# A fused attention and recurrence kernel: two PSUM banks by turns for the second and third tile's maxima, and low weight parts from PSUM copies

**Profiler page.** The page is one execution under the profiler, slowest core; times in us unless marked ns, Lnnn a source line. Parts: engine busy times, 40 slices in busy tenths (PEclk is TensorE's granted clock), DMA queues, the critical chain, the costliest instruction groups (busy, mean ns, idle before and its releaser), DMA issues.

```text
span 626.8 us, 25401 instructions; the slowest of 8 cores (624.8 to 626.8 us)
## 1 busy us (share of the span) xinstructions
PE 547.8 (87%) x10325; PEld 465.3 (74%) x10325; DVE 508.2 (81%) x1834; ACT 451.3 (72%) x1187; POOL 367.8 (59%) x404
## 2 busy tenths in 40 slices
PE   0688466899999999999999999999988899999993
PEld 0465144688777878887887778778878899999993
DVE  2796489688888888888888888888866798888885
ACT  1699265888888888888888888888886344544542
POOL 7266355888887888788788878887885000000000
PEclk9999665899999999999999999999999999999997
DMA  6900000000000000000000000000000121111111
GB/s 138 247 9 3 0 1 0 3 3 2 4 3 2 3 4 3 3 3 3 3 3 4 3 2 3 3 3 3 2 3 4 27 57 35 28 32 34 30 27 28
DMA packets 12809, 11.99 MB, mean 19 GB/s; under 512 B 2705, under 2 KB 12690, under 8 KB 12690
## 3 DMA queue, kind: packets, MB, share of 16 engines
q1 hardware_dynamic: 12258, 10.33, 7.3%
q10 hardware_dynamic: 432, 0.02, 0.0%
HBM read 6.15 MB, written 4.19 MB: 16 GB/s over the span
## 4 chain that ended last, share of the span: by engine, by line
POOL 43%; PE 26%; issue 14%; DVE 8%; ACT 6%; POOLq 0%; DVEq 0%; ACTq 0%
POOL probs_lo L355 38%; PE bank L1126 10%; PE bank L1163 6%; PE bank L1185 3%; DVE chunk_max L518 3%; POOL l_rstd L346 2%; PE bank L1047 2%; POOL l_rstd L344 2%; PE bank L998 1%; PE bank L1200 1%; ACT g_n L841 1%; ACT g_qf L825 1%; ACT probs L865 1%; PE bank L1147 1%; PE bank L1062 1%
## 5 line engine op out<-in xcount | busy, mean ns | idle before, releaser
L355 POOL TENSOR_TENSOR probs_lo<-probs,probs_hi 128x512 f16<-128x512 f32 x256 | 293.3, 1162 | 72.6 <-ACT probs L865 70.2
L518 DVE TENSOR_REDUCE chunk_max<-bank 128x1 f32<-128x512 f32 x256 | 175.2, 684 | 41.9 <-PE bank L1047 41.6
L863 ACT ACTIVATE probs_hi<-bank 128x512 f16<-128x512 f32 x256 | 154.7, 604 | 11.8 <-PE bank L1062 10.7
L865 ACT ACTIVATE probs<-bank 128x512 f32<-128x512 f32 x256 | 156.3, 611 | 0.0
L1126 PE MATMUL bank<-l_hi,U_lo 128*128 128x128 f16 x672 | 131.2, 219 | 0.0
L1126 PE MATMUL bank<-l_hi,U_hi 128*128 128x128 f16 x672 | 129.9, 219 | 0.0
L1126 PE MATMUL bank<-l_lo,U_hi 128*128 128x128 f16 x672 | 129.9, 219 | 0.0
L1047 PE MATMUL bank<-keys,queries 128*128 128x512 f16 x256 | 103.9, 406 | 26.0 <-DVE chunk_max L518 18.8
L1062 PE MATMUL bank<-queries,keys 128*128 128x128 f16 x1024 | 102.6, 224 | 10.0 <-ACT probs L865 9.5
L1073 PE MATMUL bank<-vals,probs_hi 128*128 128x66 f16 x1024 | 94.1, 193 | 0.3 <-POOL probs_lo L355 0.3
L1075 PE MATMUL bank<-vals,probs_lo 128*128 128x33 f16 x1024 | 90.3, 181 | 0.0
(11 more groups left out here) (200 smaller groups left out, 1443.2 us busy)
## 6 DMA issues: line engine op xcount, KB each, us to landing
x_all<-in_x_dram SPq DMA_DIRECT2D x16, 256.0 KB, 9.7
out_dram<-y_out SPq DMA_DIRECT2D x64, 64.0 KB, 2.1
V_raw<-in_L_ffn_V_i_dram SPq DMA_DIRECT2D x1, 256.0 KB, 9.5
U_raw<-in_L_ffn_U_i_dram SPq DMA_DIRECT2D x1, 256.0 KB, 8.9
V_raw<-in_L_ffn_V_c_dram SPq DMA_DIRECT2D x1, 256.0 KB, 8.3
U_raw<-in_L_ffn_U_c_dram SPq DMA_DIRECT2D x1, 256.0 KB, 8.1
V_raw<-in_L_ffn_V_o_dram SPq DMA_DIRECT2D x1, 256.0 KB, 7.5
U_raw<-in_L_ffn_U_o_dram SPq DMA_DIRECT2D x1, 256.0 KB, 7.2
```

The source lines that it names most:

```text
L355: pool.tensor_tensor(probs_lo[:, k % PARTS, :], probs[:, k % FULL, :], probs_hi[:, k % PARTS, :], ALU.subtract).then_inc(low_done, 1)
L518: V.tensor_reduce(chunk_max[:, c:c + 1], (peak_ps if u else first_peak_ps)[:, :], AX.X, ALU.max).then_inc(peak_read, 1)
L863: A.activation(probs_hi[:, k % PARTS, :], score_ps[k % 2][:, :], ACT.Exp, bias=LN_SHIFT, scale=score_scale)
L865: A.activation(probs[:, k % FULL, :], score_ps[k % 2][:, :], ACT.Exp, bias=LN_SHIFT, scale=score_scale).then_inc(exp_done, 1)
```

**Timings so far.**

| quantity | value |
|---|---|
| time, median of 3 runs | 629.25 us |
| time of the profiled execution | 628.63 us |
| span of the slowest core in the profile | 626.8 us |
| TensorE busy over the span | 547.8 us (87%) |
| VectorE busy | 508.2 us (81%) |
| ScalarE busy | 451.3 us (72%) |
| GpSimd busy | 367.8 us (59%) |
| `chunk_max` reductions, VectorE | 256, mean 684 ns |
| `probs_lo` subtractions, GpSimd | 256, mean 1162 ns |

**Task.**

```python
# x: (8, 64, 64, 256); one image a core: 4096 positions x 256 channels
def _L0_conv_ref(x, Wq, bq, Wk, bk, Wv, bv, Wo, bo):
    q = relu(x @ Wq + bq)            # 4096 x 32, k and v alike
    attn = softmax(q @ k.T)          # 4096 x 4096
    return relu((attn @ v) @ Wo + bo)

def _L0_ffn_ref(x, ...):             # a scan over the tokens t
    i_t = sigmoid(xi_t + h @ V_i)    # xi = x @ U_i + b_i, and so on
    g_t = tanh(xg_t + h @ V_c)
    o_t = sigmoid(xo_t + h @ V_o)
    c_new = h * c + i_t * g_t
    h_new = o_t * tanh(c_new)

x = x + _L0_conv_ref(_ln_c(x), ...)
t = t + _L0_ffn_ref(_ln_t(t), ...)   # t: the tokens of x
```

**Modification.** The `peak` products of the second and third tile (u = 1 and 2) take bank 5 for even chunks and bank 1, which is idle until the recurrence starts, for odd ones; each then waits for the reduction of the chunk two before instead of the one before. ScalarE, after each high part, writes the same scaled weights in float32 to a PSUM bank (bank 2 or bank 0 by turns), and VectorE subtracts the high part from this copy instead of scaling the weights in SBUF again. ScalarE's instructions and the steps of the setup on VectorE move to other slots.

```diff
+    HIGH_V_AT, HIGH_U_AT = ((0, 1), (0, 4), (0, 6)), ((1, 1), (1, 2), (1, 3))
...
+        def scaled_part(k):
+
+            return (z_o, z_ig[0])[k % 2][:, 0:2 * C].rearrange("p (c n) -> p c n", c=KC)
...
+        def peak_bank(u, c):
+
+            if u == 0:
+                return first_peak_ps
+            return z_ig[1] if u < LAG and c % 2 else peak_ps
...
             def low_V(g):
                 dve.wait_ge(V_high, g + 1)
                 cols = slice(g * C, (g + 1) * C)
-                V.scalar_tensor_tensor(V_lo[:, :, cols], V_raw[:, :, g, :], halves[g] * 0.5 * Z, V_hi[:, :, cols], ALU.mult, ALU.subtract)
+                V.tensor_tensor(V_lo[:, :, cols], scaled_part(g), V_hi[:, :, cols], ALU.subtract).then_inc(low_parts_done, 1)
 
             def low_U(g):
                 dve.wait_ge(U_high, g + 1)
                 cols = slice(g * C, (g + 1) * C)
-                last = V.scalar_tensor_tensor(U_lo[:, :, cols], U_raw[:, :, g, :], U_by[:, g:g + 1], U_hi[:, :, cols], ALU.mult, ALU.subtract)
-                if g == 2:
-                    last.then_inc(weights_ready, 1)
+                V.tensor_tensor(U_lo[:, :, cols], scaled_part(3 + g), U_hi[:, :, cols], ALU.subtract).then_inc(low_parts_done, 1)
...
-                if u == 0:
-                    if c < 3:
-                        state_peaks(c)
-                    if c == 3:
-                        spread_tops(misc, 4, 2)
-                    if c == 4:
-                        spans()
-                    if c == 5:
-                        scale_out_bias()
-                        low_V(0)
-                    if c == 6:
-                        factors()
-                    if c == 7:
-                        scale_bias()
-                if u == 1:
-                    if c == 0:
-                        split_bias()
-                    if c in (1, 2):
-                        low_V(c)
-                    if c in (3, 4, 5):
-                        low_U(c - 3)
-                    if c == 6:
-                        first_state()
+                if (u, c) == (0, 0):
+                    state_peaks(0)
+                    state_peaks(1)
+                if (u, c) == (0, 1):
+                    state_peaks(2)
+                if (u, c) == (0, 3):
+                    spread_tops(misc, 4, 2)
+                    spans()
+                    scale_out_bias()
+                if (u, c) == (0, 4):
+                    low_V(0)
+                if (u, c) == (0, 6):
+                    factors()
+                    low_V(1)
+                if (u, c) == (0, 7):
+                    low_V(2)
+                if (u, c) == (1, 1):
+                    scale_bias()
+                    low_U(0)
+                if (u, c) == (1, 3):
+                    split_bias()
+                if (u, c) == (1, 6):
+                    low_U(1)
+                if (u, c) == (1, 7):
+                    first_state()
+                if (u, c) == (2, 1):
+                    low_U(2)
...
             def high_V(g):
                 if g == 0:
                     act.wait_ge(l_loaded, 16 * 9)
-                A.activation(V_hi[:, :, g * C:(g + 1) * C], V_raw[:, :, g, :], ACT.Copy, scale=(0.25, 0.5, 0.25)[g] * Z).then_inc(V_high, 1)
+                wait(act, low_parts_done, g - 1)
+                A.activation(V_hi[:, :, g * C:(g + 1) * C], V_raw[:, :, g, :], ACT.Copy, scale=(0.25, 0.5, 0.25)[g] * Z)
+                A.activation(scaled_part(g), V_raw[:, :, g, :], ACT.Copy, scale=(0.25, 0.5, 0.25)[g] * Z).then_inc(V_high, 1)
...
             def peak(u, c):
-                wait(pe, peak_read, CHUNKS * u + c)
-                E.matmul((peak_ps if u else first_peak_ps)[:, :], queries[:, u * P:(u + 1) * P], keys[:, c * CH:(c + 1) * CH],
+                wait(pe, peak_read, CHUNKS * u + c - (1 if 0 < u < LAG and CHUNKS * u + c > CHUNKS + 1 else 0))
+                E.matmul(peak_bank(u, c)[:, :], queries[:, u * P:(u + 1) * P], keys[:, c * CH:(c + 1) * CH],
                          start=True, stop=True).then_inc(peak_scored, 1)
```

More of the change, by code:

```diff
@@ L146, in metaformer_layer @@
         span_ready, roots_ready = sem("span_ready"), sem("roots_ready")
-        peaks_ready, tops_turned, tops_spread, tops_back, var_scaled, wo_ready, conv_ready, weights_ready = (
-            sem("peaks_ready"), sem("tops_turned"), sem("tops_spread"), sem("tops_back"), sem("var_scaled"), sem("wo_ready"), sem("conv_ready"), sem("weights_ready"))
-        V_high, U_high, edge_rows = sem("V_high"), sem("U_high"), sem("edge_rows")
+        peaks_ready, tops_turned, tops_spread, tops_back, var_scaled, wo_ready, conv_ready = (
+            sem("peaks_ready"), sem("tops_turned"), sem("tops_spread"), sem("tops_back"), sem("var_scaled"), sem("wo_ready"), sem("conv_ready"))
+        V_high, U_high, low_parts_done, edge_rows = sem("V_high"), sem("U_high"), sem("low_parts_done"), sem("edge_rows")
         x_loaded = [sem(f"x_loaded{g}") for g in range(GROUPS)]
@@ L489, in recurrence_setup @@
             def recurrence_setup(u, c):
-                if u == 0:
-                    if c < 3:
-                        state_peaks(c)
-                    if c == 3:
-                        spread_tops(misc, 4, 2)
-                    if c == 4:
-                        spans()
-                    if c == 5:
-                        scale_out_bias()
-                        low_V(0)
-                    if c == 6:
-                        factors()
-                    if c == 7:
-                        scale_bias()
-                if u == 1:
-                    if c == 0:
-                        split_bias()
-                    if c in (1, 2):
-                        low_V(c)
-                    if c in (3, 4, 5):
-                        low_U(c - 3)
-                    if c == 6:
-                        first_state()
+                if (u, c) == (0, 0):
[25 more added lines that the diff above has]
+                    low_U(2)
             def read_peak(u, c):
                 dve.wait_ge(peak_scored, CHUNKS * u + c + 1)
-                V.tensor_reduce(chunk_max[:, c:c + 1], (peak_ps if u else first_peak_ps)[:, :], AX.X, ALU.max).then_inc(peak_read, 1)
+                V.tensor_reduce(chunk_max[:, c:c + 1], peak_bank(u, c)[:, :], AX.X, ALU.max).then_inc(peak_read, 1)
             def maximum(u):
@@ L834, in high_U @@
                     act.wait_ge(var_scaled, 1)
-                A.activation(U_hi[:, :, g * C:(g + 1) * C], U_raw[:, :, g, :], ACT.Copy, scale=U_by[:, g:g + 1]).then_inc(U_high, 1)
+                wait(act, low_parts_done, 3 + g - 1)
+                A.activation(U_hi[:, :, g * C:(g + 1) * C], U_raw[:, :, g, :], ACT.Copy, scale=U_by[:, g:g + 1])
+                A.activation(scaled_part(3 + g), U_raw[:, :, g, :], ACT.Copy, scale=U_by[:, g:g + 1]).then_inc(U_high, 1)
             def normalise(g):
@@ L925, in slot @@
                 exponential(u, c)
[L926 to L929, removed]
+                if (u, c) in HIGH_V_AT:
+                    high_V(HIGH_V_AT.index((u, c)))
+                if (u, c) in HIGH_U_AT:
+                    high_U(HIGH_U_AT.index((u, c)))
                 for n in step_at("tanh", u, c):
@@ L1134, in inputs_ig @@
                 if t == 0:
-                    pe.wait_ge(weights_ready, 1)
+                    pe.wait_ge(low_parts_done, 6)
                 pe.wait_ge(l_lo_done, min(t, TILES - 1) + 1)
```

**Outcome.** New time over old: 0.985, so faster.

The changed kernel took 619.73 us, the median of 4 runs (619.59 to 621.53), beside 629.49 us for the kernel before (median of 4): a ratio of 0.985, with a 95% interval of 0.9825 to 0.9875. It is about 9.5 us faster, more than twice the forecast 4.3 us, and outside the range. The span in the profile fell by 9.0 us, from 626.8 to 617.8.

A forecast was written before the change was run, and what follows sets the result against it. From about 70 to 111 us it took alternating products and reductions, then a full VectorE, as the bound, not TensorE. Gains of 5.6 us less 1.3 us lost gave 4.3 us: 624.6 us, range 621.6 to 627.6.

The forecast's parts named there:

- the carry to the end: From 110 us on VectorE has room, 6.41 us of 10, so earlier gains reach the end as a shift, nothing larger.
- the costing of VectorE's one-time setup steps by their lengths in the trace of before: Setup in the first two tiles: three V low parts, 3.8 us, were to cost 0.74 us each from PSUM, 1.6 us less.
- the terms for VectorE's waits: In the full stretch: 0.7 us for hidden products and 0.7 us for the third U low part, less 1 and 0.3 us.
- hidden products: While VectorE is saturated, a product running under the other bank's reduction wins little, an estimated 0.7 us.
- the third U low part moved behind the full stretch: One setup step leaves the stretch where VectorE is full, winning 0.7 us.
- a round trip: Spreading weight peaks and reading them back in one slot makes VectorE wait for TensorE, about 1 us lost.
- Banks, forecast 2.6 + 0.7 us: Four chunks ahead of the first slots win 4 x 0.65 = 2.6 us; later hidden products win an estimated 0.7 us.
- Copies, forecast 1.6 - 0.3 us: V low parts subtracted from PSUM save 1.6 us; ScalarE's six added copies, 3.8 us, half hidden, are charged 0.3 us.
- New slots, forecast 0.7 us won and 1 us lost: Moving the third U low part wins 0.7 us; weight peaks spread and read back in one slot lose about 1 us.
- ScalarE as the new limit: Strongest way to the other side: ScalarE's doubled setup work, with TensorE's half clock, limits the slots, giving 630 us.
- the risk's other half: TensorE, at half clock and less evenly fed, regains its clock later than about 107 us; part of the 630 us case.

**Why the prediction was wrong.**

The direction, the place and the carry to the end were right: VectorE bounded the stretch from about 70 to 114 us, in which the first sixteen chunks are worked off and the recurrence is set up, and what was won there came through as a shift. The sum was 4.3 us and the gain about 9.5 us (ratio 0.985, interval 0.9825 to 0.9875). The step that failed is the costing of VectorE's one-time setup steps by their lengths in the trace of before, as if a length belonged to the instruction. A second step failed beside it: the terms for VectorE's waits, which were put at almost nothing in sum.

The main cause of the outcome lies in that stretch, which fell from 42.74 to 33.51 us, 9.2 us less (these and the busy and idle times below are medians over the eight cores). It is made of three parts. In the burst of reductions ahead of the first slots, the products of the maxima take two PSUM banks by turns, and 7.03 us became 4.30, 2.7 us less (forecast 2.6). In the rest VectorE's busy time fell from 30.61 to 26.28 us with as many instructions, 4.3 us less (forecast 1.6): its setup steps are no longer held up by GpSimd's subtractions. And VectorE's idle time there fell from 5.09 to 2.92 us, 2.2 us less, where the forecast had 0.7 us for hidden products and 0.7 us for the third U low part moved behind the full stretch, less 1 us for a round trip and 0.3 us for the copies, 0.1 us in all. That GpSimd is what made the steps long is shown by cutting its subtraction in these slots to one column, with nothing of VectorE's work changed: VectorE's busy time fell from 30.61 to 25.76 us, its idle time stayed at 5.09 us, and the kernel before took 625.26 us, 5.2 us less.

- *Banks, forecast 2.6 + 0.7 us.* Alone they made the kernel 4.7 us faster (625.12 us), and taking them out of the changed kernel cost 4.4 us. The 2.6 us ahead of the slots was right: 1.39 us a chunk became 0.67 us. Behind it the traces give 1.3 us with the banks alone, of which 0.9 us is VectorE's busy time, since its steps fell elsewhere beside GpSimd's (one V low part took 0.82 us instead of 1.61), and 0.4 us idle time. So the hidden products themselves won no more than forecast.
- *Copies, forecast 1.6 - 0.3 us.* Their own term was near the mark, the three V low parts went from 3.82 to 2.06 us. But taking the copies out of the changed kernel cost 3.9 us (623.6 us), since without them later steps that the copies don't touch met GpSimd again: the ones took 1.06 us instead of 0.25, the bias scalings 1.81 us instead of 0.86.
- *New slots, forecast 0.7 us won and 1 us lost.* This was the worst term: alone they made the kernel 3.8 us faster (625.94 us). Half of that is VectorE's busy time, 1.6 us less: the output bias (1.08 to 0.38 us) and the bias scalings (1.76 to 0.86 us) left GpSimd's way, while the first U low part came into it (0.74 to 1.53 us). The other half is idle time, 1.5 us less. There the term had the wrong sign: before, VectorE waited 0.81 and 1.32 us for products where the weight peaks are spread and read back, and with both steps in one slot it waited 0.36 us for the read-back and 0.48 us for a product soon after. With GpSimd's subtraction cut to one column in both, the new slots won 0.35 us over the old ones, with an uncertainty of about 2 us, so how the gain of the slots divides is read from the traces and isn't shown by a time.
- *The parts overlap.* In the traces banks and slots alone take 4.1 and 3.2 us off the stretch, together they took off 6.1 us. Each part moves the others' steps into or out of GpSimd's operations: the bias scalings took 0.86 us with the slots alone and 1.81 us once the banks were added.
- *ScalarE as the new limit* was the named risk. It did fill, 4.97 and 5.00 us of 5 from 85 to 95 us, but the changed kernel is still 3.9 us faster with the copies than without. TensorE's clock, the risk's other half, went the other way: 0.60 of full speed before and 0.73 after over the part behind the burst, on the slowest core, so more of it at 2.4 GHz, the upper of its two levels. How much of the fallen idle time is owed to that wasn't isolated.

The trace of before had the sign, and I read past it: a mean of 1274 ns for three equal instructions that were 1.53, 1.61 and 0.68 us long. The Trainium skill names the mechanism, on the page "SBUF — State Buffer", section "Who interferes with whom": VectorE and GpSimd share a pair of SBUF ports, which a VectorE instruction with two SBUF inputs needs for its second read, against a GpSimd instruction that reads SBUF, and which copies, casts and `tensor_scalar` can take in their faster modes; whoever starts first holds it and the other blocks; `tensor_reduce` and an instruction with a single SBUF input outside those modes don't contend. The traces here agree. The reductions of 512 columns were 0.66 to 0.69 us in this stretch in every kernel, the subtraction with a PSUM operand 0.69 us beside GpSimd's subtractions, the one with two inputs from SBUF up to 1.61 us in the kernel before.

**What to carry to other kernels.**

Before costing a step on a full VectorE, look at the spread of equal instructions, not their mean, and lay the long ones over GpSimd's timeline: the excess over the shortest is a wait written down as busy time, and an operand in PSUM or another slot removes it. Moving steps between slots then has an effect beyond the steps moved, so the parts of such a change don't add up, and each has to be tried both alone and taken out of the whole. Count the full engine's busy and idle time apart, and over all cores: a step moved into a wait wins there too, and one core can wait longer than the rest. A second bank is worth most where a product and its reduction alternate with nothing else to do, and less where the reducing engine is full.

**What the runs showed of the hardware that was not expected.**

- A wait for GpSimd shows as a longer VectorE instruction, not as idle time, even on one partition: the 1x256 scaling took 1.08 us beside GpSimd's full subtractions and 0.34 us beside its one-column ones; the 128x128 16-bit scaling took 0.87 us and 0.25 us.
- It works both ways. With only the two banks by turns added to the kernel before, a GpSimd subtraction that began at 97.66 us, just after a VectorE subtraction with both inputs in SBUF, took 1.86 us instead of 1.16. VectorE's and GpSimd's timelines of that kernel:

```profile
97.56 0.95 DVE L476 TENSOR_TENSOR bias_parts<-bias_raw,bias_parts 32x768 f16<-32x768 f32 x1
97.66 1.86 POOL L361 TENSOR_TENSOR probs_lo<-probs,probs_hi 128x512 f16<-128x512 f32 x1 [0.55 <-ACT probs L871]
```
